# Attention turn in another order on three engines: two turned blocks behind the scores, both halves of u behind them

## The chip, the cores and the metric

One NeuronCore of one Trainium2 chip runs the whole program in one launch. The metric is the time of that launch on the device in microseconds; the median of several runs stands for a kernel. Engines in the profile: PE is TensorE (PEld its weight loads), DVE is VectorE, ACT is ScalarE, POOL is GpSimd, SP is SyncE, which issues most of the DMAs.

## The reference, cut to what matters

A macaron block on 32 sequences of 512 tokens, 256 wide, all float32: half a mixture-of-experts layer, single-head causal attention, and half a mixture-of-experts layer again, each on a layer-normalised input and added to the residual.

```python
def _L0_attn_ref(x, W_q, W_k, W_v, W_o):
    q = jnp.einsum('btd,ed->bte', x, W_q)
    k = jnp.einsum('btd,ed->bte', x, W_k)
    v = jnp.einsum('btd,ed->bte', x, W_v)
    scores = jnp.einsum('bqd,bkd->bqk', q, k) * scale
    scores = jnp.where(causal, scores, -jnp.inf)
    att = jax.nn.softmax(scores, axis=-1)
    y = jnp.einsum('bqk,bkd->bqd', att, v)
    return jnp.einsum('btd,ed->bte', y, W_o)

x = x + 0.5 * _L0_ffn_ref(_layernorm(x, axis=-1), ...)
x = x + _L0_attn_ref(_layernorm(x, axis=-1), ...)
x = x + 0.5 * _L0_ffn_ref(_layernorm(x, axis=-1), ...)
```

The expert layer (`_L0_ffn_ref`) normalises its rows, routes each of 8 experts to its 2048 best tokens, and runs two matrix products with a GELU between them; the change doesn't touch it.

## The kernel before

The program runs in stages that all engines end together: a scan over the tokens (first norm and router logits), routing and experts, the attention stage, routing and experts again. The change lies in the attention stage alone, in the functions `att_turn` of ScalarE (L771), VectorE (L1206) and TensorE (L1471). `att_turn` of GpSimd (L585) and of SyncE (L428) stay as they are.

A group is one sequence of 512 tokens, four tiles (q = 0 to 3) of 128. The stage is a pipeline over 32 groups: in turn c the engines work on group c (statistics of the first norm on VectorE, its factors on GpSimd), z = c-1 (its normalised rows zz and their float16 halves zr, which SyncE turns with four DMA transposes into zc), f = c-3 (u and v), a = c-4 (the attention of the group), r = c-5 (statistics and rows of the second norm, x2 to z2), d = c-6 (their float16 halves z2r, turned with four DMA transposes into z2c), and the router logits of the second norm (group c-6 on TensorE, evicted one turn later on VectorE). A step is left out when its group is not in 0 to 31, so the second norm's transposes and logits are there from turn 6 on. Every engine runs its steps in the order in which they are written, and semaphores join the engines, so the written order is the order of the work.

The products are of three float16 products each, with high and low halves of both sides (`split3`, L1263): ScalarE copies the high half out of PSUM or SBUF (`hi_half`, `pth`, the copies to zr and z2r), VectorE or GpSimd subtracts it for the low half (`lo_half`, `ptl`, L596, L589).

For the group a, `scores` (L1424) makes four score blocks q of 128 x 128(q+1) in PSUM banks 0 to 3, each ended by a mask product (L1433). `biases` (L1210) takes a block's row maximum, negated, on VectorE; `exponent` (L774) makes the probabilities pr and their row sums on ScalarE. `pt` (L1435) turns a block's probabilities on TensorE into bank 6 or 7, `pth` and `ptl` split them, and `values` (L1444) multiplies them with v into bank q; `residual` (L1194) scales that and adds the input. `u_part` and `v_part` (L1454, L1462) make the halves of u and v of the group f in banks 4 and 5; u and v use the same banks, so v's halves wait for u's low halves, and the next u waits for v's low halves. Bank 7 also holds the router logits, so `pt` of block 1 waits for their eviction (`group_logits`, L867).

The second norm's path: GpSimd's factors (L593), ScalarE's rows z2 (L819), in the next turn ScalarE's copy to z2r (L789), GpSimd's low half (L589), SyncE's four transposes to z2c (L438), and TensorE's logits at the end of the turn:

```python
                if on(l):
                    pe.wait_ge(s_ptl, TG * min(a + 1, NG))
                    pe.wait_ge(s_z2c, 16 * TG * (l + 1))
                    pe.wait_ge(s_lge, NG + l)
                    logit_products(7, z2c[:, l % 2, 0], z2c[:, l % 2, 1]).then_inc(s_lg, 1)
```

SyncE's turn has the order x in (c+2), x out (r), z2c transposes and z out (d), zc transposes (z).

Of the kernel before, what the change touches and what calls it, by code (L numbers as in the profile page):

```python
# [53 lines left out]
def macaron(nc, x, wq, wk, wv, wo_t, norm_w, router_t, router_b, fc1_t, fc1_b, fc2_t, fc2_b, out):  # L54
# [8 lines left out]
    TG = S // P  # L63
    NG = T // S
# [17 lines left out]
    WIDE = 8  # L82
# [16 lines left out]
    with ctx:  # L99
# [217 lines left out]
        def on(g):  # L317

            return 0 <= g < NG
# [290 lines left out]
        def _(act):  # L610
# [146 lines left out]
            def hi_half(ready, n, dst, done, k):  # L757
                act.wait_ge(ready, KD * n + (k + 1))
                copy(dst[:, k, :], bank(4 + k)).then_inc(done, 1)
# [11 lines left out]
            def att_turn(c):  # L771
                z, f, a, r, d = c - 1, c - 3, c - 4, c - 5, c - 6

                def exponent(q):  # L774
                    act.wait_ge(s_max, TG * a + (q + 1))
                    wait(act, s_ptp, TG * (a - 1) + (q + 1))
                    if q == 0:
                        wait(act, s_x2, TG * (a - 1))
                    act.activation(pr[:, q, 0:P * (q + 1)], bank(q)[:, 0:P * (q + 1)], ACT.Exp,
                                   bias=nbias[:, q:q + 1], scale=SCORE, accum_out=rsum[:, a % 2, q:q + 1]).then_inc(s_prob, 1)  # L780

                if on(a):
                    hi_half(s_v, a, v_flat_h[:, a % 2], s_vh, 1)
                    exponent(0)
                    exponent(1)
                if on(d):
                    act.wait_ge(s_z2, d + 1)
                    wait(act, s_z2c, 16 * TG * d)
                    copy(z2r[:, :, 0, :], z2[:, d % 2]).then_inc(s_z2h, 1)  # L789
                if on(a):  # L790
                    exponent(2)
                    exponent(3)
                if on(f):
                    hi_half(s_u, f, u_h, s_uh, 0)
                if on(a):
                    pth(a, 0)
                    pth(a, 1)
                if on(z):
                    act.wait_ge(s_scale, z + (NG // 2 + 1))
                    wait(act, s_zrl, z - 1)  # L800
                    rows(zz[:, z % 2], xin[:, z % WIDE], z % 2, (0, 1))
                if on(f):
                    hi_half(s_u, f, u_h, s_uh, 1)
                if on(a):
                    pth(a, 2)
                if on(z):
                    rows(zz[:, z % 2], xin[:, z % WIDE], z % 2, (2, 3)).then_inc(s_z, 1)
                if on(f):
                    hi_half(s_v, f, v_flat_h[:, f % 2], s_vh, 0)
                if on(a):  # L810
                    pth(a, 3)
                if on(z):
                    act.wait_ge(s_z, z + (NG + 1))
                    wait(act, s_zc, 16 * TG * z)
                    copy(zr[:, :, 0, :], zz[:, z % 2]).then_inc(s_zrh, 1)
                if on(r):
                    act.wait_ge(s_scale2, r + 1)
                    wait(act, s_zst[r % 2], 16 * (NG // 2) + 16 * (r // 2))
                    rows(z2[:, r % 2], x2[:, r % 2], 2 + r % 2, range(TG)).then_inc(s_z2, 1)  # L819

            for c in range(NG + DEPTH):
                att_turn(c)
# [7 lines left out]
        def _(dve):  # L830
# [375 lines left out]
            def att_turn(c):  # L1206
                f, a, r, l = c - 3, c - 4, c - 5, c - 7
                v, ring = a % 2, a % WIDE

                def biases(q):  # L1210
                    dve.wait_ge(s_s, TG * a + (q + 1))
                    if q == 0:
                        wait(dve, s_prob, TG * a)
                    link(dve.tensor_reduce(nmax[:, q:q + 1], bank(q)[:, 0:P * (q + 1)], AX.X, ALU.max, negate=True))
                    dve.tensor_scalar(nbias[:, q:q + 1], nmax[:, q:q + 1], SCORE, None, ALU.mult).then_inc(s_max, 1)

                if on(a):
                    biases(0)
                    lo_half(s_vh, a, v_flat_l[:, v], v_flat_h[:, v], s_vl, 1)
                    biases(1)  # L1220
                if on(r):
                    dve.wait_ge(s_x2, TG * (r + 1))
                    wait(dve, s_scale2, r - 1)
                    stats(x2[:, r % 2], 2 + r % 2).then_inc(s_mv2, 1)
                if on(a):
                    biases(2)
                    biases(3)
                if on(l):
                    group_logits(l, 7, NG)
                if on(f):  # L1230
                    lo_half(s_uh, f, u_l, u_h, s_ul, 0)
                if on(a):
                    ptl(a, 0)
                    ptl(a, 1)
                if on(f):
                    lo_half(s_uh, f, u_l, u_h, s_ul, 1)
                if on(a):
                    residual(a, 0, v, ring)
                    ptl(a, 2)
                    residual(a, 1, v, ring)  # L1240
                if on(f):
                    lo_half(s_vh, f, v_flat_l[:, f % 2], v_flat_h[:, f % 2], s_vl, 0)
                if on(a):
                    ptl(a, 3)
                if on(c):
                    dve.wait_ge(s_in[c % WIDE], 16 * (NG // WIDE + c // WIDE + 1))
                    wait(dve, s_scale, c + (NG // 2 - 1))
                    stats(xin[:, c % WIDE], c % 2).then_inc(s_mv, 1)
                if on(a):
                    residual(a, 2, v, ring)  # L1250
                    residual(a, 3, v, ring)

            for c in range(NG + DEPTH):
# [8 lines left out]
        def _(pe):  # L1262
# [208 lines left out]
            def att_turn(c):  # L1471
                f, a, l = c - 3, c - 4, c - 6
                if on(a):
                    for q in range(TG):
                        scores(a, a % 3, q)
                if on(f):
                    u_part(f, 0)
                if on(a):
                    pt(a, 0)
                    pt(a, 1)  # L1480
                if on(f):
                    u_part(f, 1)
                if on(a):
                    values(a, 0)
                    pt(a, 2)
                    values(a, 1)
                if on(f):
                    v_part(f, 0)
                if on(a):
                    pt(a, 3)  # L1490
                    values(a, 2)
                if on(f):
                    v_part(f, 1)
                if on(a):
                    values(a, 3)
# [5 lines that stand above are left out]
# [39 lines left out]
```

## Time and profile before

| what | us |
|---|---|
| median of 3 runs | 2226.8 (2223.19 to 2227.55) |
| the profiled execution | 2223.74 |
| its span, first to last instruction | 2222.0 |
| scan, first routing and experts | up to about 898 |
| attention stage | about 898 to 1435 |
| second routing and experts | from about 1435 |

The page of the profile, its busy times over the whole span: PE 1911.7 us (86%), PEld 1335.2 (60%), DVE 1414.2 (64%), ACT 1452.2 (65%), POOL 1253.7 (56%). All times are counted from the span's start. A row of a timeline has start and length in us, the engine, the line of the code, the operation, what it writes and reads, shapes, and in brackets the idle time of the engine before it with what ended it. A row of the table by stage gives a stretch and its length, the busy time (with the number of instructions) of PE, PEld, DVE, ACT and POOL, the granted TensorE clock as a share of full speed, the busy share of the DMA engines and their GB/s. SPq is SyncE's queue: the length is that of the issue. The start of a turn is taken as the first score product of its group.

### The profile page before, as it was taken

What the parts mean: (1) busy time and instruction counts of PE and PEld (TensorE: products, weight loads), DVE (VectorE), ACT (ScalarE), POOL (GpSimd) and SP (SyncE); (2) the same over time, 40 slices, a digit from 0 to 9 for tenths busy, and PEclk for the clock granted to TensorE, in tenths of its full rate; (3) what the DMA queues carried; (4) which work ended last, traced back from release to release, by engine and by line L of the source; (5) the groups of instructions that cost most, each with busy time, mean ns of one, the idle gap of its engine ahead of it and who ended that gap; (6) DMA issues with size and microseconds to landing.
All of it is one profiled execution on the core that took longest, in us unless ns stands there. A gap on an engine that the chain in (4) does not pass through costs nothing. (4 is left out here: it accounts for less than half of the span.)

```text
span 2222.0 us, 40995 instructions
## 1 busy us (share of the span) xinstructions
PE 1911.7 (86%) x14720; PEld 1335.2 (60%) x14720; DVE 1414.2 (64%) x4037; ACT 1452.2 (65%) x2800; POOL 1253.7 (56%) x1272
## 2 busy tenths in 40 slices
PE   5722899999999999599999999415999999999997
PEld 4621566666666666366667667302666666666665
DVE  7988765555555543377777777497765555555542
ACT  6954667666666666377777777355566766666764
POOL 4302487776776766354454454202787766767765
PEclk9555999999999999799999999757999999999999
DMA  8893455555655644468878776503455656646543
GB/s 300 289 309 113 113 100 113 97 104 97 104 106 97 102 68 59 99 145 181 175 167 183 174 167 144 144 0 76 108 101 116 103 91 115 105 85 120 84 65 44
DMA packets 423419, 275.56 MB, mean 124 GB/s; under 512 B 299056, under 2 KB 402480, under 8 KB 422960
## 3 DMA queue, kind: packets, MB, share of 16 engines
q1 hardware_dynamic: 365872, 205.65, 37.1%
q0 software_dynamic: 57344, 67.29, 20.6%
q8 instruction: 117, 1.92, 0.4%
q14 instruction: 86, 0.70, 0.1%
HBM read 120.76 MB, written 101.71 MB: 100 GB/s over the span
## 5 line engine op out<-in xcount | busy, mean ns | idle before, releaser
L1090 DVE SCALAR_TENSOR_TENSOR hid_l<-hf,hid_h 128x512 f16<-128x512 f32 x512 | 354.9, 697 | 441.0 <-ACT hid_h L614 437.6
L1266 PE MATMUL ps<-w_h,hid_h 128*128 128x256 f16 x2048 | 558.4, 273 | 0.0
L1267 PE MATMUL ps<-w_l,hid_h 128*128 128x256 f16 x2048 | 558.3, 273 | 0.0
L1268 PE MATMUL ps<-w_h,hid_l 128*128 128x256 f16 x2048 | 558.2, 273 | 0.0
L700 ACT ACTIVATE hf<-ps,b 128x512 f32<-128x512 f32 x512 | 346.8, 677 | 101.1 <-PE ps L1268 96.1
L538 POOL DMA_INDIRECT xe<-z_d,tok x256 | 271.0, 1058 | 250.5 <-DVE gate_at L1077 173.1
L1266 PE MATMUL ps<-xt,w_h 128*128 128x512 f16 x1024 | 391.3, 382 | 15.4 <-DMA xt<-xs 15.4
L1267 PE MATMUL ps<-xt,w_h 128*128 128x512 f16 x1024 | 391.1, 382 | 0.0
L1268 PE MATMUL ps<-xt,w_l 128*128 128x512 f16 x1024 | 390.9, 382 | 0.0
L614 ACT ACTIVATE ys<-yb,weight 128x256 f32<-128x256 f32 x256 | 128.1, 506 | 345.7 <-DVE yb L1108 336.8
L614 ACT ACTIVATE hid_h<-hf 128x512 f16<-128x512 f32 x512 | 322.4, 630 | 16.2
L548 POOL DMA_INDIRECT weight<-gate_d,gate_at x256 | 257.3, 1005 | 86.3 <-issue 76.8
L558 POOL DMA_INDIRECT x_d<-ys,tok x128 | 208.5, 1629 | 113.7 <-ACT ys L614 79.0
L558 POOL DMA_INDIRECT out<-ys,tok x128 | 208.0, 1625 | 114.3 <-ACT ys L614 80.2
L1266 PEld LDWEIGHTS ps<-w_h,hid_h 128*128 128x128 f16 x2048 | 200.4, 98 | 49.9 <-issue 0.3
L1267 PEld LDWEIGHTS ps<-w_l,hid_h 128*128 128x128 f16 x2048 | 200.4, 98 | 49.7 <-issue 0.3
L1268 PEld LDWEIGHTS ps<-w_h,hid_l 128*128 128x128 f16 x2048 | 200.4, 98 | 23.2
L1268 PEld LDWEIGHTS ps<-xt,w_l 128*128 128x128 f16 x1024 | 100.8, 98 | 122.9 <-issue 3.6
L1266 PEld LDWEIGHTS ps<-xt,w_h 128*128 128x128 f16 x1024 | 101.2, 99 | 111.1 <-DMA xt<-xs 15.9
L1108 DVE TENSOR_TENSOR yb<-ps,b_now 128x256 f32<-128x256 f32 x256 | 108.0, 422 | 91.8 <-PE ps L1268 91.5
L1267 PEld LDWEIGHTS ps<-xt,w_h 128*128 128x128 f16 x1024 | 100.8, 98 | 94.9 <-issue 2.7
L596 POOL TENSOR_TENSOR zr<-zz,zr 128x1024 f16<-128x1024 f32 x32 | 68.2, 2131 | 157.4 <-ACT zr L614 157.4
(256 smaller groups left out, 3763.4 us busy)
## 6 DMA issues: line engine op xcount, KB each, us to landing
w_st<-fc_t SPq DMA_DIRECT2D x32, 1024.0 KB, 5.9
xin<-x SPq DMA_DIRECT2D x32, 512.0 KB, 5.6
z_d<-zz SPq DMA_DIRECT2D x32, 512.0 KB, 4.1
xin<-x_d SPq DMA_DIRECT2D x32, 512.0 KB, 4.5
out<-x SPq DMA_DIRECT2D x32, 512.0 KB, 5.3
z_d<-z SPq DMA_DIRECT2D x32, 512.0 KB, 3.3
xe<-z_d,tok POOLq DMA_INDIRECT x256, 3.3
xt<-xs SPq DMA_TRANSPOSE x256
```

The costliest lines, as they stand in the source:

```text
L538: pool.indirect_dma_start(xe[:, n % 2, t, :], None, rows, bass.IndirectOffsetOnAxis(ap=tok[:, E % 3, k:k + 1].bitcast(U32), axis=0)).then_ ...
L548: pool.indirect_dma_start(weight[:, E % 3, k:k + 1], None, gate_d, bass.IndirectOffsetOnAxis(ap=gate_at[:, E % 3, k:k + 1].bitcast(U32), a ...
L558: pool.indirect_dma_start(acc, bass.IndirectOffsetOnAxis(ap=tok[:, E % 3, k:k + 1].bitcast(U32), axis=0), ys[:, n % 2, t, :], None, comput ...
L596: pool.tensor_tensor(zr[:, :, 1, :], zz[:, z % 2], zr[:, :, 0, :], ALU.subtract).then_inc(s_zrl, 1)
L614: return act.activation(dst, src, ACT.Copy, **kw)
L700: act.activation(hf[:, f % HF, :], bank(FC1[f % 3]), ACT.Gelu, bias=b1[:, e, f:f + 1], scale=1.0 / WS).then_inc(s_gelu, 1)
L1090: dve.scalar_tensor_tensor(hid_l[:, n % 2, f, :], hf[:, f % HF, :], HS, hid_h[:, n % 2, f, :], ALU.mult, ALU.subtract).then_inc(s_hl, 1)
L1108: dve.tensor_tensor(yb[:, n % 2, t, :], bank(4 + t % 2)[:, 0:D], b2_now[:, n // NC % 2], ALU.add).then_inc(s_yb, 1)
L1266: pe.matmul(dst, lh, rh, start=first, stop=False)
L1267: pe.matmul(dst, lh, rl, start=False, stop=False)
L1268: return pe.matmul(dst, ll, rh, start=False, stop=last)
```

## The change

It reorders steps within a turn on three engines. Nothing is added or removed. TensorE: blocks 0 and 1 are turned directly behind the scores, then both halves of u follow, values 0 and 1, blocks 2 and 3, half of v, values 2, the other half of v, values 3. ScalarE: three exponents, pth 0 and 1, the fourth exponent, the copy to z2r, both halves of u, one row tile of zz, pth 2 and 3, the other three tiles; the high half of v's second half moves from the head of the next turn into the rows of z2. VectorE: the eviction of the router logits moves behind the second maximum, all maxima and ptl 0 and 1 come before the statistics of x2, both low halves of u follow each other, ptl 2 and 3 too, and the low half of v's second half moves to before the last residual of its own turn.

```diff
--- before.py
+++ after.py
@@ -780,35 +780,30 @@
                                    bias=nbias[:, q:q + 1], scale=SCORE, accum_out=rsum[:, a % 2, q:q + 1]).then_inc(s_prob, 1)
 
                 if on(a):
-                    hi_half(s_v, a, v_flat_h[:, a % 2], s_vh, 1)
                     exponent(0)
                     exponent(1)
+                    exponent(2)
+                    pth(a, 0)
+                    pth(a, 1)
+                    exponent(3)
                 if on(d):
                     act.wait_ge(s_z2, d + 1)
                     wait(act, s_z2c, 16 * TG * d)
                     copy(z2r[:, :, 0, :], z2[:, d % 2]).then_inc(s_z2h, 1)
-                if on(a):
-                    exponent(2)
-                    exponent(3)
                 if on(f):
                     hi_half(s_u, f, u_h, s_uh, 0)
-                if on(a):
-                    pth(a, 0)
-                    pth(a, 1)
+                    hi_half(s_u, f, u_h, s_uh, 1)
                 if on(z):
                     act.wait_ge(s_scale, z + (NG // 2 + 1))
                     wait(act, s_zrl, z - 1)
-                    rows(zz[:, z % 2], xin[:, z % WIDE], z % 2, (0, 1))
-                if on(f):
-                    hi_half(s_u, f, u_h, s_uh, 1)
+                    rows(zz[:, z % 2], xin[:, z % WIDE], z % 2, (0,))
                 if on(a):
                     pth(a, 2)
+                    pth(a, 3)
                 if on(z):
-                    rows(zz[:, z % 2], xin[:, z % WIDE], z % 2, (2, 3)).then_inc(s_z, 1)
+                    rows(zz[:, z % 2], xin[:, z % WIDE], z % 2, (1, 2, 3)).then_inc(s_z, 1)
                 if on(f):
                     hi_half(s_v, f, v_flat_h[:, f % 2], s_vh, 0)
-                if on(a):
-                    pth(a, 3)
                 if on(z):
                     act.wait_ge(s_z, z + (NG + 1))
                     wait(act, s_zc, 16 * TG * z)
@@ -816,7 +811,11 @@
                 if on(r):
                     act.wait_ge(s_scale2, r + 1)
                     wait(act, s_zst[r % 2], 16 * (NG // 2) + 16 * (r // 2))
-                    rows(z2[:, r % 2], x2[:, r % 2], 2 + r % 2, range(TG)).then_inc(s_z2, 1)
+                    rows(z2[:, r % 2], x2[:, r % 2], 2 + r % 2, (0, 1))
+                if on(f):
+                    hi_half(s_v, f, v_flat_h[:, f % 2], s_vh, 1)
+                if on(r):
+                    rows(z2[:, r % 2], x2[:, r % 2], 2 + r % 2, (2, 3)).then_inc(s_z2, 1)
 
             for c in range(NG + DEPTH):
                 att_turn(c)
@@ -1216,38 +1215,37 @@
 
                 if on(a):
                     biases(0)
-                    lo_half(s_vh, a, v_flat_l[:, v], v_flat_h[:, v], s_vl, 1)
                     biases(1)
+                if on(l):
+                    group_logits(l, 7, NG)
+                if on(a):
+                    biases(2)
+                    biases(3)
+                    ptl(a, 0)
+                    ptl(a, 1)
                 if on(r):
                     dve.wait_ge(s_x2, TG * (r + 1))
                     wait(dve, s_scale2, r - 1)
                     stats(x2[:, r % 2], 2 + r % 2).then_inc(s_mv2, 1)
-                if on(a):
-                    biases(2)
-                    biases(3)
-                if on(l):
-                    group_logits(l, 7, NG)
                 if on(f):
                     lo_half(s_uh, f, u_l, u_h, s_ul, 0)
-                if on(a):
-                    ptl(a, 0)
-                    ptl(a, 1)
-                if on(f):
                     lo_half(s_uh, f, u_l, u_h, s_ul, 1)
                 if on(a):
                     residual(a, 0, v, ring)
                     ptl(a, 2)
+                    ptl(a, 3)
                     residual(a, 1, v, ring)
                 if on(f):
                     lo_half(s_vh, f, v_flat_l[:, f % 2], v_flat_h[:, f % 2], s_vl, 0)
-                if on(a):
-                    ptl(a, 3)
                 if on(c):
                     dve.wait_ge(s_in[c % WIDE], 16 * (NG // WIDE + c // WIDE + 1))
                     wait(dve, s_scale, c + (NG // 2 - 1))
                     stats(xin[:, c % WIDE], c % 2).then_inc(s_mv, 1)
                 if on(a):
                     residual(a, 2, v, ring)
+                if on(f):
+                    lo_half(s_vh, f, v_flat_l[:, f % 2], v_flat_h[:, f % 2], s_vl, 1)
+                if on(a):
                     residual(a, 3, v, ring)
 
             for c in range(NG + DEPTH):
@@ -1473,21 +1471,20 @@
                 if on(a):
                     for q in range(TG):
                         scores(a, a % 3, q)
-                if on(f):
-                    u_part(f, 0)
                 if on(a):
                     pt(a, 0)
                     pt(a, 1)
                 if on(f):
+                    u_part(f, 0)
                     u_part(f, 1)
                 if on(a):
                     values(a, 0)
+                    values(a, 1)
                     pt(a, 2)
-                    values(a, 1)
+                    pt(a, 3)
                 if on(f):
                     v_part(f, 0)
                 if on(a):
-                    pt(a, 3)
                     values(a, 2)
                 if on(f):
                     v_part(f, 1)
```

## Rows read from the trace of the kernel before

**Rows 1.** The table by stage: window, length, busy us by engine, clock, DMA.

```profile
961.70:1402.50 440.80, 408.55 (x3713) 299.92 (x3711) 341.80 (x1108) 333.83 (x746) 215.48 (x337) 1.00 0.77 167
...
930.00:1418.00 488.00, 446.95 (x4034) 328.31 (x4032) 376.77 (x1221) 365.95 (x817) 232.40 (x361) 1.00 0.74 162
1418.00:1430.00 12.00, 0.78 (x24) 0.72 (x24) 0.19 (x1) 3.13 (x5) 4.04 (x7) 0.50 0.40 100
```

**Rows 2.** The waits of PE from 930 to 1390; total us, times, longest.

```profile
PE ps L1441 <- DVE logits L870: 17.8, 27, 0.9
PE ps L1266 <- DVE pt_l L1191: 12.1, 30, 1.4
```

**Rows 3.** The PE timeline: first score product of turns 4, 6 and 35.

```profile
933.13 0.22 PE L1266 MATMUL ps<-zc,u_h 128*128 128x128 f16 x1
...
961.69 0.22 PE L1266 MATMUL ps<-zc,u_h 128*128 128x128 f16 x1
...
1402.54 0.22 PE L1266 MATMUL ps<-zc,u_h 128*128 128x128 f16 x1
```

**Rows 4.** The PE timeline of the turn from 1144.68; brackets: idle before, releaser.

```profile
1144.68 0.22 PE L1266 MATMUL ps<-zc,u_h 128*128 128x128 f16 x1
...
1148.10 0.22 PE L1433 MATMUL ps<-causal,ident_b 128*128 128x128 bf16 x1
...
1149.45 0.27 PE L1441 MATMUL ps<-ident,pr 128*128 128x128 f32 x1
...
1150.37 0.41 PE L1441 MATMUL ps<-ident,pr 128*128 128x128 f32 x2 [0.65 <-DVE logits L870]
...
1150.62 0.38 PE L1266 MATMUL ps<-zc,g_h 128*128 128x512 f16 x1
...
1152.41 0.28 PE L1266 MATMUL ps<-v_h,pt_h 128*128 128x256 f16 x1 [0.33 <-DVE pt_l L1191]
...
1159.08 0.17 PE L1300 MATMUL ps<-rw_h,z2c 128*128 128x8 f16 x1
...
1159.68 0.22 PE L1266 MATMUL ps<-zc,u_h 128*128 128x128 f16 x1
```

**Rows 5.** The ACT timeline of the same turn.

```profile
1147.36 1.05 ACT L614 ACTIVATE z2r<-z 128x1024 f16<-128x1024 f32 x1
...
1150.16 0.69 ACT L779 ACTIVATE pr<-ps,nbias 128x512 f32<-128x512 f32 x1
...
1150.84 0.59 ACT L614 ACTIVATE u_h<-ps 128x512 f16<-128x512 f32 x1
```

**Rows 6.** The POOL timeline of the same turn.

```profile
1148.48 2.12 POOL L589 TENSOR_TENSOR z2r<-z,z2r 128x1024 f16<-128x1024 f32 x1 [2.39 <-ACT z2r L614]
```

**Rows 7.** The SP timeline of this turn and of the turn from 1342.51.

```profile
1151.37 6.22 SPq L425 DMA_TRANSPOSE z2c<-z2r  x4
...
1348.46 5.17 SPq L425 DMA_TRANSPOSE z2c<-z2r  x4
```

**Rows 8.** The DVE timeline of the turn from 1144.68.

```profile
1149.26 0.68 DVE L1214 TENSOR_REDUCE nmax<-ps 128x1 f32<-128x512 f32 x1
1149.98 0.15 DVE L1215 TENSOR_SCALAR nbias<-nmax 128x1 f32<-128x1 f32 x1
```

**Rows 9.** The SP and PE timelines behind the last attention turn.

```profile
1418.24 5.12 SPq L425 DMA_TRANSPOSE z2c<-z2r  x4
...
1414.96 0.17 PE L1300 MATMUL ps<-rw_h,z2c 128*128 128x8 f16 x1 [0.80 <-issue]
...
1424.69 0.17 PE L1300 MATMUL ps<-rw_h,z2c 128*128 128x8 f16 x1 [8.98 <-DMA z2c<-z2r]
```

**Rows 10.** Tile z2c: last transpose of the turn from 1342.51, issue to landing.

```profile
L425 SPq DMA_TRANSPOSE z2c<-z2r x1: 1267/1267/1267, 1352.4 to 1352.4; - x1
...
DMA to landing us min/median/max: 4.0/4.0/4.0
```

**Rows 11.** The PE timeline of the last attention turn.

```profile
1408.23 0.41 PE L1441 MATMUL ps<-ident,pr 128*128 128x128 f32 x2 [1.94 <-DVE logits L870]
```

## The prediction

> **What bounds the kernel now.** I read the table by stage first. The change touches the attention stage alone. From the first to the last steady turn of it, TensorE is busy 408.55 of 440.80 us at a granted clock of 1.00 [rows 1], so the stage looks bound by TensorE, with 32 us of holes. The waits say where the holes are: 17.8 us before the transposes (L1441) that wait for VectorE's logits, 12.1 us before the value products that wait for pt_l [rows 2]. The starts of the score products give the length of a turn: 28.56 us for the first two turns, and (1402.54 - 961.69) / 29 = 15.20 us each for the 29 after them, in which the second norm also runs [rows 3]. The timeline of one turn places the holes. A half of u takes 1.29 (from 1148.10 to 1149.45, less 0.06 of the mask product). Counted from the turn's start at 1144.68, the first turned block follows u's first half at 4.77, the second comes at 5.69 where 4.77 + 0.12 = 4.89 was possible, and the first value product at 7.73 where 5.94 + 1.29 = 7.23 was possible; the logits start at 14.40 and the turn ends at 15.00 [rows 4]. So TensorE without waits needs 15.00 - 0.80 - 0.50 = 13.7 us, of which the logits are the last 0.6.
>
> A second chain runs beside this one. The logits read z2c, the second norm's rows after the DMA transposes, and scores of the next turn stand behind the logits on TensorE. ScalarE copies z2 to z2r at 2.68 [rows 5], GpSimd makes the low half from 3.80 to 5.92 [rows 6], SyncE issues four transposes, at 6.69 in this turn because earlier DMAs hold its queue, and at 5.95 in the turn from 1342.51, straight behind GpSimd [rows 7]. Landing to logits fits just inside 14.40. The mean of 15.20 against 15.00 says that it is late now and then.
>
> **The change, part by part.** No instruction is added or removed; all of it is order.
>
> TensorE's order: the first two turned blocks go directly behind the scores, then both halves of u. The two exponents they need end before the scores do, and the logits' eviction that held the second block moves ahead of the third maximum on VectorE, so the 0.80 goes. The values come behind 2 x 1.29 of u, in which ScalarE and VectorE split both blocks, so the 0.50 goes as well. Later steps (third and fourth block, v, values 2 and 3) I followed in the same way and found at most 0.1 of waiting. TensorE would reach the logits at 13.7 - 0.6 = 13.1.
>
> ScalarE's order: this is the step that counts. Before, the z2r copy stood behind the second exponent, at 2.68. Now it stands behind the fourth, with the first two pth between. Both pth are ready by about 4.1 and fit ahead of the fourth exponent. That exponent waits for the scores' last block, whose mask product starts at 3.42 and takes 0.22 [rows 4]; VectorE then needs 0.72 to the start of the bias and 0.15 for it [rows 8], and from the end of the bias it is 0.03 to the exponent and 0.68 more to ScalarE's next operation [rows 5]. With 0.04 from TensorE to VectorE (an estimate from that 0.03): 3.42 + 0.22 + 0.04 + 0.87 + 0.71 = 5.26. On VectorE the statistics of x2 move behind the maxima, which brings the reduce of the last block to 3.68 from 4.58 [rows 8], but the copy still comes 2.58 later than now.
>
> GpSimd follows: 5.26 + 1.12 (the step from copy start to its start, as now) = 6.38, and 2.12 of work gives 8.50. Its queue then runs the factors of the second norm 2.6 later, to about 10.5; ScalarE reads them only at 11.8, behind the zr copy, so nothing waits. The low half of zr stands behind these and starts at about 11.9, slightly sooner than now, since fewer things stand ahead of the zr copy on ScalarE.
>
> SyncE's order is unchanged: x in, x out, z2c, z out, zc. All but z2c are pulled by others and end early: walked through with the durations of now, the zc transposes end about 3.9 into the next turn and x in and x out by 5.1, so SyncE stands waiting from 5.1 and issues the first z2c transpose at 8.50 + 0.03 = 8.53.
>
> From that issue to the logits I take bounds from rows. The last group but one of the stage, with nothing beside it, needs 1424.69 - 1418.24 = 6.45 [rows 9]. In the turn from 1342.51 the fourth transpose is issued at 1352.4 and lands 4.0 later, so from 1348.46 it is 7.9, and 8.0 with the step to TensorE [rows 7, 10]. Below 6.45 I see nothing: four issues in a row, with three gaps, and one landing are in it. The new place is nearer to the lower row: x out is issued some 3.5 us ahead of z2c (8.5 less 5.1), not directly in front of it. I take 6.7, for some turns in which another transfer is in the way. The logits then start at 8.53 + 6.7 = 15.23, and the turn ends 0.61 later, at 15.84. TensorE, ready at 13.1, stands idle for 2.1 us in every turn. That is the new wait; behind it on TensorE are the next scores, and so the exponents, the next z2r copy and the next transposes. It closes a loop, and nothing hides it.
>
> Moved at no cost: the second half of v is evicted at the end of its own turn, not at the head of the next. By the same walk ScalarE does it at about 12.8 and VectorE at 13.8 to 14.5, and the value products that need it start at 6.4 of the next turn. VectorE's last residual ends at about 14.9, before the next scores. Their cover is TensorE's wait at the logits; were that gone, VectorE's end at 14.9 would hold the next maxima and a turn would be about 14.2, not 13.7.
>
> The sum: 29 turns x (15.84 - 15.20) = +18.6. The last attention turn has its logits at 12.42 now (1414.96 - 1402.54) [rows 3, 9] and at 15.23 then, +2.8; the tail behind it keeps its steps. The first two turns have no second norm and gain what TensorE's waits cost, 28.56 - 2 x 13.7 = 1.2. Together +20.2. The profiled execution took 2223.7 us (span 2222.0 and 1.7 around it): 2243.9. The median of the three runs lies 3.1 above it, so I forecast 2247.
>
> **A rule and a row.** The rows show the granted clock at 1.00 (the level of 2.4 GHz) from 930 to 1418, over waits of TensorE of up to 1.94 us, and at 0.50 (1.2 GHz) only in the stretch in which TensorE stood for 8.98 us waiting for z2c [rows 1, 9, 11]. The Trainium skill, page "TensorE: Matmul & The Clock Gate", section "HAM oscillation — how this bites in real kernels", says that a wait which returns in every step of a loop can throttle the clock again in every step. By the row the wait of 2.1 us costs itself alone; by the rule it could cost the next scores their speed as well, which is the fourth rival.
>
> **The rivals.** *The loop at its dearer end.* If the transposes meet other transfers as in the turn from 1342.51, issue to logits is 7.2 to 8.0. At 8.0 a turn is 8.53 + 8.0 + 0.61 = 17.14: 29 x 1.94 + 4.1 - 1.2 = +59, 2286 by the median. For it: the 4.0 of a landing in a turn without x in [rows 10]. Against it: the undisturbed group at 6.45 [rows 9].
>
> *Faster: TensorE keeps the turn.* If z2c landed by 13.1, the turn would be TensorE's 13.7 or VectorE's 14.2: 29 x 1.0 to 1.5 saved, 2182 to 2197 with the first two turns, say 2190. It decides at one point, whether the last transpose lands before TensorE ends the last value product. For it: TensorE is the busiest engine and both its waits vanish. Against: it needs the copy at 3.4 at the latest, and the fourth maximum alone ends at 4.36. The Trainium skill, page "Perfetto Trace Analysis", section "Identifying the Most-Contended Engine", says to optimise the engine with the highest occupancy first; by that rule this rival would win, and by the rows of the z2r chain it does not.
>
> *No change.* The order saves the holes and the loop gives them back in equal parts, 15.2 a turn: 2227. The loop would have to be 0.4 shorter than its undisturbed sum, 8.53 + 6.45 + 0.61 = 15.59.
>
> *The clock falls in each wait.* The scores, 3.64 to their end, would take twice as long, and the loop 3.4 more a turn: about 2345. The rows speak against it.
>
> **How the numbers follow.** The loop with issue to logits of 6.45 to 7.2: 0.62; its sum runs from 29 x 0.39 + 2.6 - 1.2 = +12.7 (2239.5) to 29 x 1.14 + 3.3 - 1.2 = +35 (2262). The dearer end, to 2286: 0.24. Faster: 0.06. No change: 0.05. The clock: 0.03. The range reaches 3 or 4 us below the first case, since the median may sit nearer to the profiled execution, and into the second: 2236 to 2279, some 0.8. A difference of 0.2% is about what a measurement of this kernel can tell from none; slower beyond it 0.89, within 0.05, faster 0.06.
>
> **What would show it.** In the profile after: the waits at L1441 for the logits and at L1266 for pt_l nearly gone; in their place TensorE idle some 2 us before L1300 in every turn, released by the DMA of z2c; the z2r copy at 5.3 of the turn, behind four exponents; GpSimd's low half to 8.5; SyncE waiting for GpSimd before z2c; turns of 15.6 to 16.4; a clock of 1.00. I am wrong if the logits follow the last values without a wait, if the turn is below 15.2, or if first issue to logits is not between 6.4 and 8.

## The result, and the profile after

The changed kernel takes 2282.3 us (median of 8 runs, 2281.08 to 2293.87) against 2226.56 (8 runs, 2223.19 to 2228.63) beside it: a recorded ratio of 1.0263, 95% interval 1.0245 to 1.0281 (the medians alone give 1.0250). That is 55.7 us slower. The forecast was +20, and the time lies 3 us above the range. The profiled execution took 2283.95 us, its span is 2282.2.

The table by stage of the kernel after (window, length, busy us by engine, then clock, DMA share, GB/s) answers to [rows 1]. Its first line is the 29 turns in which the second norm runs, the others are the scores of two single turns:

```profile
963.40:1456.10 492.70, 435.48 (x3713) 312.09 (x3711) 355.22 (x1113) 339.90 (x747) 216.43 (x337) 0.94 0.65 149
1249.11:1252.70 3.59, 3.59 (x35) 2.42 (x32) 1.83 (x7) 1.51 (x6) 0.31 (x2) 1.00 1.16 145
1095.62:1099.20 3.58, 3.58 (x29) 2.30 (x26) 1.47 (x6) 1.02 (x4) 0.31 (x2) 0.67 0.78 181
```

The same work (3713 products) takes 492.7 us, where [rows 1] has 440.80, and the granted clock is 0.94 instead of 1.00. In the turn from 1249.11 the scores run at full clock. In the turn from 1095.62 they start at the lower level (1.2 GHz), and 29 products are recorded in the stretch that holds 35 in the other.

The waits of the kernel after from 965 to 1456 (engine, line, releaser; total us, times, longest) answer to [rows 2]:

```profile
POOL z2r L589 <- ACT z2r L614: 218.1, 29, 13.5
...
PE ps L1298 <- issue: 51.8, 29, 3.4
...
PE ps L1264 <- DVE pt_l L1190: 5.5, 29, 0.4
```

The wait of TensorE's turned blocks (`pt`) for VectorE's logits is gone. The one for pt_l has fallen from 12.1 to 5.5 us, and what is left of it stands before the values of block 2. In their place TensorE waits before the logits of every turn, 51.8 us in 29 turns; the two waits of [rows 2] come to 29.9.

The timelines of the kernel after (start, us, engine, line, operation; in brackets the idle time before it) answer to [rows 3 to 8]. They show the turn from 1249.11 and, from the PE timeline, some starts of other turns:

```profile
963.39 0.22 PE L1264 MATMUL ps<-zc,u_h 128*128 128x128 f16 x1
...
1095.02 0.17 PE L1298 MATMUL ps<-rw_h,z2c 128*128 128x8 f16 x1 [1.44 <-issue]
...
1095.62 0.22 PE L1264 MATMUL ps<-zc,u_h 128*128 128x128 f16 x1
...
1100.72 0.22 PE L1431 MATMUL ps<-causal,ident_b 128*128 128x128 bf16 x1
...
1112.93 0.22 PE L1264 MATMUL ps<-zc,u_h 128*128 128x128 f16 x1
...
1248.50 0.17 PE L1298 MATMUL ps<-rw_h,z2c 128*128 128x8 f16 x1 [1.43 <-issue]
...
1249.11 0.22 PE L1264 MATMUL ps<-zc,u_h 128*128 128x128 f16 x1
...
1252.53 0.22 PE L1431 MATMUL ps<-causal,ident_b 128*128 128x128 bf16 x1
...
1254.38 1.04 ACT L614 ACTIVATE z2r<-z 128x1024 f16<-128x1024 f32 x1
...
1255.50 2.14 POOL L589 TENSOR_TENSOR z2r<-z,z2r 128x1024 f16<-128x1024 f32 x1 [6.00 <-ACT z2r L614]
...
1257.66 5.12 SPq L425 DMA_TRANSPOSE z2c<-z2r  x4
...
1264.12 0.17 PE L1298 MATMUL ps<-rw_h,z2c 128*128 128x8 f16 x1 [1.43 <-issue]
...
1264.73 0.22 PE L1264 MATMUL ps<-zc,u_h 128*128 128x128 f16 x1
...
1456.14 0.27 PE L1264 MATMUL ps<-zc,u_h 128*128 128x128 f16 x1
```

The turn from 1249.11 is the loop of the forecast: copy at 5.27, GpSimd from 6.39 to 8.53, first transpose at 8.55, logits at 15.01, turn 15.62. The turn from 1095.62 is the same turn with slow scores. Their last mask product starts at 5.10 instead of 3.42, and the turn takes 17.31, 1.69 more. In the mean the 29 turns take (1456.14 - 963.39) / 29 = 16.99.

The granted clock over the first 3.6 us of each of these turns is below 0.70 in 18 of the 29 and 1.00 in the other 11. In these 18 the last mask product starts late, by about 1.7 us in 16 of them and by 1.2 to 1.3 in two, 29 us in all. The rest of 16.99 - 15.62 = 1.37 a turn, 39.7 us, is 10 us, in turns in which z2c lands later than in the turn shown: first issue to logits takes 6.46 there and up to 8.4 in others. The starts at 1095.62 and 1249.11 have the same wait before them, 1.44 and 1.43.

### The profile page after: what moved, and what is told of

Read it like the earlier page. It is cut to its first block and busy times, and to the rows that moved or that the text cites. A ratio compares the mean times of both kernels' runs of the same rounds, so it can differ in the third digit from the quotient of the medians.

```text
span 2282.2 us, 40995 instructions
## 1 busy us (share of the span) xinstructions
PE 1939.7 (85%) x14720; PEld 1346.8 (59%) x14720; DVE 1427.8 (63%) x4037; ACT 1458.5 (64%) x2800; POOL 1256.1 (55%) x1272
## 5 line engine op out<-in xcount | busy, mean ns | idle before, releaser
L614 ACT ACTIVATE hid_h<-hf 128x512 f16<-128x512 f32 x512 | 322.4, 630 | 16.3
L589 POOL TENSOR_TENSOR z2r<-z,z2r 128x1024 f16<-128x1024 f32 x32 | 68.2, 2132 | 243.1 <-ACT z2r L614 243.1
L1264 PEld LDWEIGHTS ps<-xt,w_h 128*128 128x128 f16 x1024 | 101.3, 99 | 115.0 <-DMA xt<-xs 17.5
L779 ACT ACTIVATE pr<-ps,nbias 128x128 f32<-128x128 f32 (+3 forms) x128 | 67.6, 528 | 147.2 <-DVE nbias L1214 146.7
```

What stands on the lines that cost most here:

```text
L589: pool.tensor_tensor(z2r[:, :, 1, :], z2[:, d % 2], z2r[:, :, 0, :], ALU.subtract).then_inc(s_z2l, 1)
L614: return act.activation(dst, src, ACT.Copy, **kw)
L1264: pe.matmul(dst, lh, rh, start=first, stop=False)
```

## The experiments

My theory after the result was that the forecast's loop came as computed, and that TensorE's clock falling at the head of the turn made up the rest. The rival was that the DMA transposes, the loop's dearer end, account for the difference. Later runs ask what limits the turn once the loop is cut. All ratios are to the kernel before on the same chip; brackets are 95% intervals.

| kernel | median us | ratio | us a turn | turns with fallen clock |
|---|---|---|---|---|
| after | 2282.3 | 1.0263 [1.0245, 1.0281] | 16.99 | 18 |
| e4_before_z2r_late | 2285.0 | 1.0246 [1.0218, 1.0273] | 17.03 | 0 |
| e2_fill | 2257.4 | 1.0125 [1.0097, 1.0153] | 16.23 | 0 |
| e9_fill6 | 2257.1 | 1.0125 [1.0104, 1.0146] | 16.30 | 4 |
| e7_before_logits_later | 2222.8 | 0.9972 [0.9962, 0.9982] | 14.99 | 0 |
| e1_z2r_early | 2221.7 | 0.9966 [0.9952, 0.9980] | 15.04 | 5 |
| e5_z2r_mid | 2220.9 | 0.9964 [0.9949, 0.9979] | 15.08 | 3 |
| e10_xout_scalar | 2219.1 | 0.9966 [0.9953, 0.9978] | 14.83 | 4 |
| e8_early_x_behind | 2208.9 | 0.9906 [0.9882, 0.9931] | 14.51 | 0 |
| e3_logits_later | 2200.3 | 0.9875 [0.9849, 0.9901] | 14.26 | 0 |
| e6_both | 2200.0 | 0.9865 [0.9840, 0.9889] | 14.35 | 0 |
| e11_best | 2195.9 | 0.9852 [0.9834, 0.9871] | 14.01 | 0 |

The turn is the mean of the same 29 turns, from the starts of the score products.

### The clock: products that fill the wait

```diff
                     pe.wait_ge(s_ptl, TG * min(a + 1, NG))
+                    pe.wait_ge(s_lge, NG + l)
+                    for _ in range(16 if on(a) else 0):
+                        pe.matmul(bank(7)[:, D:2 * D], g_h[:, 0, 0:P], g_h[:, 0, :], start=True, stop=True)
                     pe.wait_ge(s_z2c, 16 * TG * (l + 1))
-                    pe.wait_ge(s_lge, NG + l)
```

> The changed kernel with 16 products of 128 x 256 more per turn on TensorE, in the wait before the logits, into a part of bank 7 that nobody reads: about 1.74 us of work in a wait of about 2 us. Theory A (the fallen clock in 18 of 29 turns costs 1.67 us each): the clock stays at 1.00, a turn takes 15.6 to 15.9 though TensorE has more to do, 2238 to 2254. Theory C (the lengthened turns come from transposes that land late, and the clock only goes along): nothing gained, 2276 to 2295.

The second dose has 6 in place of 16:

> The changed kernel with 6 fill products a turn in TensorE's wait before the logits, instead of 16 (their results are read by nothing). Sixteen of them ended 0.14 behind the fourth transpose's landing (15.06 against 14.92), which made a clean turn 15.77 instead of 15.62. Six end near 14.0, so about 0.8 of the wait is left, and nothing is pushed back. Clock theory (the speed of the next scores hangs on how long TensorE has stood still, and a shortened wait keeps it): granted clock 1.00 through the stage, clean turns of 15.62, 2250 to 2257 us. Rival (only a wait that is filled to its end helps): the clock falls in turns as in the changed kernel, 2265 to 2284 us. If the first fill worked through something else than the clock, the gain goes with the number of products: 2270 to 2276.

The first took 2257.4, 3 us above what the clock theory expected and 19 below the rival's lower end; the second 2257.1, at the upper end of the clock theory. The table by stage of the kernel with 16 products, the 29 turns but for a little at both ends:

```profile
963.00:1432.00 469.00, 453.44 (x4144) 343.45 (x4143) 354.04 (x1108) 338.70 (x744) 215.36 (x335) 1.00 0.68 156
```

The clock is 1.00 throughout, with over 400 products more than in the kernel after. The fill ends a little late: in the turn from 1092.48 its last product starts at 15.06, and the fourth transpose had landed at 14.95, so a turn without disturbance takes 15.77. That is 0.15 x 29 = 4 us lost to the fill itself. Within the 29 turns the gain is (16.99 - 16.23) x 29 = 22 us. These 4 and 3 us more of late landings than in the kernel after make it 29, which is what the slow starts cost; the rest of the 25 us lies outside these turns.

With 6 products the waits of TensorE and the table by stage (almost all of the 29 turns, then the scores of two turns) read:

```profile
PE ps L1298 <- DMA z2c<-z2r: 34.7, 28, 2.7
```

```profile
963.00:1432.00 469.00, 428.87 (x3844) 316.31 (x3843) 354.02 (x1111) 338.02 (x744) 216.15 (x337) 0.99 0.68 155
...
1239.45:1243.05 3.60, 3.60 (x36) 2.43 (x33) 1.83 (x7) 1.51 (x6) 0.33 (x2) 1.00 0.92 152
1337.99:1341.60 3.61, 3.61 (x26) 2.35 (x23) 1.12 (x5) 1.02 (x4) 0.00 (x0) 0.54 0.78 181
```

A wait of 0.75 is left in the undisturbed turns, about half of the 29, and they take 15.60. The clock falls in four turns only, and the waits before these are 1.75 to 2.4, where the transposes came late; three other waits, of 1.95 to 2.72, had no fall behind them. So the gain does not go with the number of products, and the wait need not be filled to its end. Within the 29 turns the gain is 20 us; the four falls that are left cost 6 and the landings 3 more than in the kernel after, 29 again. The clock theory is shown in both doses, and about 29 us of the 55.7 belong to it. What is left against 15.6 a turn are late landings, about 13 us in either kernel.

### The z2r copy by itself

One step of the change on the kernel before; the rest of the order stays as it was:

```diff
                 if on(a):
                     exponent(0)
                     exponent(1)
-                if on(d):
-                    ... copy(z2r ...)
+                    exponent(2)
+                    exponent(3)
+                if on(d):
+                    ... copy(z2r ...)
-                if on(a):
-                    exponent(2)
-                    exponent(3)
```

> The kernel before with one step of the change alone: ScalarE's copy to z2r behind the fourth exponent, all else in the old order. Theory A: the copy starts at 6.2 of the turn instead of 2.7, the loop is 6.17 + 1.12 + 2.12 + 0.03 + 6.45 + 0.61 = 16.5 undisturbed, TensorE (ready at 14.4) waits 1.5 before the logits: 2262 if the clock stays, up to 2315 if it falls in each turn. Theory B (the late copy matters little, the rest of the order costs): 2222 to 2235.

It took 2285.0, 23 us above the 2262 expected with the clock kept: this one step costs as much as the whole change. The timeline of the turn from 1236.60 in this kernel:

```profile
1242.77 1.04 ACT L614 ACTIVATE z2r<-z 128x1024 f16<-128x1024 f32 x1
...
1243.89 2.13 POOL L589 TENSOR_TENSOR z2r<-z,z2r 128x1024 f16<-128x1024 f32 x1 [6.12 <-ACT z2r L614]
...
1245.28 0.28 PE L1265 MATMUL ps<-v_h,pt_h 128*128 128x256 f16 x1 [1.27 <-DVE pt_l L1190]
...
1246.04 5.13 SPq L425 DMA_TRANSPOSE z2c<-z2r  x4
...
1252.52 0.17 PE L1299 MATMUL ps<-rw_h,z2c 128*128 128x8 f16 x1 [0.41 <-issue]
...
1253.12 0.22 PE L1265 MATMUL ps<-zc,u_h 128*128 128x128 f16 x1
```

The copy comes at 6.17, the first transpose at 9.44, the logits at 15.92, again 6.48 from issue to logits, and the turn is 16.52. In other turns issue to logits takes up to 7.6; that is 15 of the 23 us, and the rest is not accounted for. Here TensorE's wait is split over three places, and the clock stays at 1.00 in all 29 turns. So the whole change trades: its loop is 0.9 shorter (15.62 against 16.52), and its one long wait comes with the slow starts.

The opposite, in the changed kernel: the copy back behind the second exponent, or behind the third.

```diff
                     exponent(0)
                     exponent(1)
+                if on(d):
+                    ... copy(z2r ...)
+                if on(a):
                     exponent(2)
                     pth(a, 0)
                     pth(a, 1)
                     exponent(3)
-                if on(d):
-                    ... copy(z2r ...)
```

> The changed kernel with one step put back: ScalarE's copy to z2r stands behind the second exponent again, all else in the new order. Theory A (the late copy closes a loop through z2c that sets the turn): the copy starts at about 2.5 to 3.1 of the turn, z2c lands by 13, TensorE's wait before the logits is gone, the clock stays at 1.00 and a turn takes 13.7 to 14.3, set by TensorE or VectorE: 2183 to 2205. Theory B (the new order of TensorE and VectorE costs by itself): turns stay above 15.2, 2227 or more.

> The changed kernel with one step moved: the z2r copy stands behind the third exponent instead of the fourth. It should start at 3.8 of the turn (the third exponent ends at 3.69 now), GpSimd works from 4.9 to 7.0, the first z2c transpose is issued at 7.06, and by the undisturbed 6.45 the logits start at 13.5 and a clean turn is 14.1. Loop theory (the place of the copy sets the turn one to one): 14.1 to 15.0 a turn, 2195 to 2220 us, and no fallen clock, since TensorE stands for 0.4 us or less. Rival (the queue of SyncE is what ends last as soon as the copy is no longer late, as with the copy behind the second exponent): 14.9 to 15.3 a turn, 2217 to 2232 us.

2221.7 lies 17 us above what was expected of it, and 2220.9 lies one above the loop theory's end, inside the rival's range. In both, TensorE's wait before the logits was smaller and not gone (25.6 and 16.3 us in all, against 51.8), and the clock still fell in five and in three turns. Copies at 2.4 and 3.7 give the same time, but not in the same way. The timelines of GpSimd and SyncE in the turn from 1083.53 of the kernel with the copy behind the third exponent:

```profile
1088.33 2.13 POOL L589 TENSOR_TENSOR z2r<-z,z2r 128x1024 f16<-128x1024 f32 x1 [3.33 <-ACT z2r L614]
...
1089.79 0.51 SPq L434 DMA_DIRECT2D out<-x  x1
1090.49 6.02 SPq L425 DMA_TRANSPOSE z2c<-z2r  x4
```

The first z2c transpose is issued at 6.96, straight behind GpSimd, and so it is in 24 of the 29 turns: the copy still sets the start. But x out now stands right ahead, and issue to logits takes 6.6 to 8.7 in place of the 6.45 expected. With the copy behind the second exponent the queue holds z2c as well, in 21 of the 29 turns. The timeline of SyncE, with GpSimd's low half, in the turn from 1175.51 of that kernel:

```profile
1175.92 5.70 SPq L425 DMA_TRANSPOSE zc<-zr  x4
...
1179.18 2.13 POOL L589 TENSOR_TENSOR z2r<-z,z2r 128x1024 f16<-128x1024 f32 x1 [1.34 <-ACT z2r L614]
...
1181.67 0.58 SPq L421 DMA_DIRECT2D xin<-x_d  x1
1182.30 0.51 SPq L434 DMA_DIRECT2D out<-x  x1
1182.90 6.22 SPq L425 DMA_TRANSPOSE z2c<-z2r  x4
```

GpSimd is done at 1181.31, and SyncE starts z2c at 1182.90, behind zc, x in and x out. The four issues take 6.22 there, and 5.12 in the kernel after with SyncE waiting. In these turns the queue has become what ends last.

### What the queue holds

On the kernel with the early copy, x in and x out go behind the second norm's transposes:

```diff
-                if on(c + 2):
-                    x_in(c + 2)
-                if on(r):
-                    ... sp.dma_start(group(outf, r), x2[:, r % 2]) ...
                 if on(d):
                     ...
                     sp.dma_start(group(z_d, d), z2[:, d % 2]).then_inc(s_zst[d % 2], 16)
+                if on(c + 2):
+                    x_in(c + 2)
+                if on(r):
+                    ... sp.dma_start(group(outf, r), x2[:, r % 2]) ...
```

> The changed kernel with the z2r copy behind the second exponent and, on SyncE, x in and x out moved from ahead of the z2c transposes to behind them and z out. With the copy early alone, z2c's first issue came at 5.7 to 7.6 of the turn, behind zc, x in and x out, and the turn was 15.04. If the queue's order is what held it, the first issue comes at 5.0 to 6.5, the fourth transpose lands by 11.5 to 13.2, and the turn is TensorE's 13.7 to 14.2: 2182 to 2200 us. If the queue's total (eight transposes at 1.3, three other DMAs at 0.6, 12.2 us) or the landing times set it whatever the order, 14.6 to 15.2 a turn, 2210 to 2227 us.

The first took 2208.9, between the two theories. The timeline of SyncE at the turn from 1166.91 of that kernel:

```profile
1166.17 1.05 SPq L439 DMA_DIRECT2D out<-x  x1
1167.32 7.29 SPq L425 DMA_TRANSPOSE zc<-zr  x4
1174.71 5.15 SPq L425 DMA_TRANSPOSE z2c<-z2r  x4
```

Now z2c is issued in 5.15 but starts at 7.80 of the turn. The four zc transposes behind x out take 7.29 to issue, against the 5.1 of four transposes with nothing ahead of them. The order only chooses which transposes stand behind the plain DMAs.

The second takes x out off SyncE:

```diff
-                if on(r):
-                    ... sp.dma_start(group(outf, r), x2[:, r % 2]) ...
...
+                    act.wait_ge(s_x2, TG * (r + 1))
+                    act.dma_start(group(outf, r), x2[:, r % 2]).then_inc(s_x2st[r % 2], 16)
```

> The kernel with the early z2r copy and x in behind the z2c transposes, with x out taken off SyncE: ScalarE issues it ahead of the second norm's rows. The transfers are the same, the queue is another. If SyncE's one queue is what held the first z2c transpose at 6.7 to 7.6 of the turn (zc behind z out, x in and x out), it is issued at 5.7 to 6.5 now, turns are 13.7 to 14.2 and the time 2188 to 2200 us. If the transfers themselves are the limit whatever queue they stand in, 14.4 to 14.7 a turn, 2204 to 2214. If the issue on ScalarE costs more than SyncE gains, over 2214.

At 2219.1 it is in the range of the third case, but the rows show another reason than the issue's 0.4 us on ScalarE. The first z2c transpose is issued at 5.7 to 6.8 of the turn, nearly as the queue theory says, and yet the turn grows from 14.51 to 14.83, in part by four slow starts. The timeline of the turns from 1139.37 and 1154.60, with the rows of tile z2c on landing (the first from two transposes, the third and fourth of their turn, the second from one, the fourth):

```profile
1145.62 5.13 SPq L425 DMA_TRANSPOSE z2c<-z2r  x4
...
1149.89 0.39 ACTq L813 DMA_DIRECT2D out<-x  x1
...
1160.28 5.11 SPq L425 DMA_TRANSPOSE z2c<-z2r  x4
...
1165.13 0.38 ACTq L813 DMA_DIRECT2D out<-x  x1
```

```profile
DMA to landing us min/median/max: 2.5/3.5/4.4
...
DMA to landing us min/median/max: 2.6/2.6/2.6
```

In the first of these turns x out starts 0.4 after the fourth transpose, which lands after 4.4 us, and the turn takes 15.23. In the second it starts 1.0 after it, the landing takes 2.6, and the turn is 13.67, TensorE's own. In the kernel before, the first z2c transpose of the turn from 1144.68, right behind x out in SyncE's own queue, took 5.3 us to land. The Trainium skill, page "DMA: Bandwidth & Descriptors", section "Rules for kernel authors", says that spreading DMAs over several issuing engines gains no bandwidth, since they share the same engines, and saves issue time alone. This pair of turns agrees, with 4.4 against 2.6 us.

The other turns fit for the most part. Up to the turn from 1287.20 the fourth transpose lands in 2.5 to 2.8 us where x out starts 0.9 or more behind it, and in 4.0 to 5.2 where it starts 0.7 or less behind it or ahead of it. In three later turns the landing takes 3.9 to 4.2 though x out starts 1.0 to 1.7 behind. So x out is the likely cause in most turns; no run moves it alone.

### The loop cut: logits one turn later

```diff
-DEPTH = 7
+DEPTH = 8
...
-                f, a, l = c - 3, c - 4, c - 6
+                f, a, l = c - 3, c - 4, c - 7
```

VectorE's eviction of them, and the wait for bank 7 that goes with it, move by a turn in the same way. Applied to the kernel after, to that with the copy early as well, and to the kernel before:

> The changed kernel with the late copy kept, but the second norm's logits made one turn later on TensorE and evicted one turn later on VectorE (one turn more at the end), so that they read what landed a turn before. Theory A: the loop is cut, no wait before the logits, a turn takes 13.7 to 14.3, 2183 to 2208. Theory C (the DMA queue itself can't carry eight transposes and three transfers in less than 15 us): turns of 15.2 or more, 2227 and above, with SyncE's issues back to back.

> The changed kernel with both remedies: the z2r copy behind the second exponent, and the logits of the second norm one turn later. If the loop through the logits is the only thing that the early copy serves, this equals the kernel with later logits alone, 2198 to 2206 us (14.03 in most turns). If the late turns left there (14.2 to 15.9) come from the late copy and the transposes behind it, the turn is 13.7 to 14.0 throughout and the time 2185 to 2197. If a busier SyncE or the two later exponents cost more than that, over 2206.

> The kernel before with one step moved: the logits of the second norm and their eviction one turn later. Nothing of the new order is in it. It cuts the chain from z2c to the next scores, and leaves TensorE the waits inside the turn (0.80 for bank 7, 0.50 for pt_l). If these waits set the turn before, it stays at 15.0, and 2215 to 2226 us follow; the new order is then worth 15.0 - 14.0 = 1 us a turn, some 25 us, by the side of the changed kernel with later logits (2200). If the arrival of z2c set the turn before, this kernel gains as much as that one and comes to 2195 to 2208, and the new order is worth nothing by itself.

The waits of TensorE in the kernel after with this one edit, from 965 to 1375:

```profile
PE ps L1264 <- DVE pt_l L1190: 9.2, 29, 0.7
PE ps L1264 <- DVE u_l L1186: 2.6, 4, 1.2
```

The wait at the logits is gone, and so are the slow starts; 2200.3 is inside its expectation, and 17 of the 29 turns take 14.02 or 14.03. With the early copy in addition, 2200.0, nothing is gained in time, but the turns differ. Undisturbed ones take 13.67 instead of 14.03, as TensorE no longer waits for pt_l in them. More turns are disturbed, because the early copy itself has to wait until the transposes of the turn before have landed and z2r is free. The waits of ScalarE there with the early copy (from 965 to 1380), then with the late one (from 965 to 1375):

```profile
ACT z2r L614 <- DMA z2c<-z2r: 20.6, 22, 1.7
...
ACT z2r L614 <- DMA z2c<-z2r: 5.9, 6, 1.8
```

On the kernel before, 2222.8, the other order keeps its holes in the PE timeline:

```profile
1143.54 0.22 PE L1266 MATMUL ps<-zc,u_h 128*128 128x128 f16 x1
...
1149.24 0.41 PE L1441 MATMUL ps<-ident,pr 128*128 128x128 f32 x2 [0.65 <-DVE logits L870]
1151.27 0.28 PE L1266 MATMUL ps<-v_h,pt_h 128*128 128x256 f16 x1 [0.33 <-DVE pt_l L1191]
...
1158.54 0.22 PE L1266 MATMUL ps<-zc,u_h 128*128 128x128 f16 x1
```

All but two of its turns take 15.0. So the new order is worth 2222.8 - 2200.3 = 22 us once nothing waits for z2c; the change bought that and lost it with its own copy step.

In the longer turns left with the late copy (up to 15.9) it is this wait that lengthens them. With x out issued by ScalarE, by the same edit as above, on the kernel with the later logits:

> The changed kernel with the second norm's logits one turn later (2200 us, 14.26 a turn in the mean, 14.03 in 18 of 29 turns) and x out issued by ScalarE. If the turns over 14.03 come from SyncE's queue, the mean falls to 14.0 to 14.1 and the time to 2192 to 2197 us. If they come from the transfers or from elsewhere, 2197 to 2204; if the issue lengthens ScalarE's turn, over 2204.

```profile
965.53 0.22 PE L1263 MATMUL ps<-zc,u_h 128*128 128x128 f16 x1
...
1371.68 0.22 PE L1263 MATMUL ps<-zc,u_h 128*128 128x128 f16 x1
```

These two starts from the PE timeline give 406.15 / 29 = 14.01, and 2195.9 us, inside the first case of its expectation, is the fastest kernel here. Its interval overlaps with that of the kernel without the ScalarE step, so the step shows in the turns (14.01 against 14.26) and not surely in the time.

## Why the prediction was right or wrong

**Right: the holes.** Both of TensorE's waits in [rows 2] went from their places, as followed through in the forecast. The first two turns gained 0.5 (28.07 against 28.56), not 1.2. Of later steps the forecast had "at most 0.1 of waiting"; the wait for pt_l before the values of block 2 is there in every turn, and without the loop TensorE takes 14.03 and not 13.7. In the loop this cost nothing: with logits that start at 15.01 it left a wait of 1.43 where the forecast had 2.1.

**Right: the loop.** Copy 5.27 (forecast 5.26), GpSimd to 8.53 (8.50), first issue 8.55 (8.53), TensorE's wait at the logits in every turn. The copy step alone, put into the kernel before, shows that this is where the loss comes from.

**Sized with a small miss: issue to logits.** I took 6.7. Undisturbed turns measured 6.46, the lower bound from [rows 9], and a turn 15.62 instead of 15.84. Other turns were longer: the 11 turns at full clock average 16.06. By the division of the result, late landings are 10 us, where the 0.22 between 15.84 and 15.62 allowed for 6.4. That is +4.

**Wrong: "By the row the wait of 2.1 us costs itself alone".** This is the step that failed. It rested on [rows 11], one wait of 1.94 in one turn without a fall of the clock. In the kernel after, a wait of about 1.4 us or more stands before the logits of every one of the 29 turns, and 18 of these turns started their scores at half the clock, at about 1.7 a time: 29 us that the sum had at zero. With the 4 of the landings this is the gap between the forecast turn and the measured one, (16.99 - 15.84) x 29 = 33 us. Between the profiled executions the gap is 40 (2283.95 against the 2243.9 of the sum): 1.0 more is in the last attention turn, which starts slow as well and has its logits at 16.23 instead of 15.23, 0.7 in the first two turns, and 5 lie outside these turns and stay unexplained. Both doses of fill made the kernel faster by 25 us by keeping the clock. The rival that named the mechanism had a chance of 0.03 and a price of 3.4 in all turns. It erred the other way: the clock came back within the scores, so each fall cost half of that, and 11 turns had none. A rival of a fall in some turns, at a bounded price, was not among my cases. The time lies close to the 2286 of the loop at its dearer end, but by coincidence: issue to logits reached 8.0 in two of the 29 turns.

The Trainium skill's rule on waits in a loop (page "TensorE: Matmul & The Clock Gate", section "HAM oscillation — how this bites in real kernels") was weighed in the forecast and set aside for one row. The trace after agrees with it in 18 turns and not in 11.

**The faster rival's condition was not enough.** It asked for the copy at 3.4 at the latest. With the copy at 2.4 the turn was 15.04, since in most turns SyncE's queue and the transfers beside z2c then came last. Only the later logits, which take z2c off the path, brought TensorE near 13.7: 14.03 in most turns, and 13.67 in undisturbed turns with the early copy besides. VectorE's steps and their order are the same in those two kernels, so its end, from which I worked out 14.2, does not hold the turn there.

For this rival I cited the Trainium skill, page "Perfetto Trace Analysis", section "Identifying the Most-Contended Engine", by TensorE's matmul time. The section judges TensorE's headroom by MFU (its share of peak arithmetic) and by the busy share of its weight loads. In [rows 1] the weight loads (PEld) are 299.92 of 440.80 us, less than VectorE's 341.80, so by that measure the rule did not favour this rival as plainly as I wrote.

**Open.** Why the clock falls after one wait of 1.44 and holds after another of 1.43 is not settled. What delays single transposes in the kernel after is not either; that a meeting with x out does so is likely from the rows of the kernel with x out on ScalarE, and not isolated.

## What to carry to other kernels

When a reorder moves one small step of a side chain, follow that chain to the engine that waits for it; here one copy moved by 2.6 us closed a loop that cost more than the new order gained. If the busiest engine gets a new wait in every turn, price the lower clock behind it too, in some of the turns, even where a single wait of that length did no harm. The remedy was to take the consumer off the loop (the logits a turn later), not to hurry the producer, which passed the end to the DMA queue and its transfers.

## What the runs showed of the hardware

- The same wait of TensorE came before a start at full clock (1.43, then 1.00) and before a start at the lower level (1.44, then 0.67 over the scores). Where the kernel before with a late copy split its waits, up to 2.1 us at one place and up to 1.4 at the logits, no turn started slow.
- Six products, started 0.11 us apart and put into a wait of 1.4, cut the slow starts from 18 to 4 and made the kernel faster by 25 us, though they compute nothing that is read.
- In single turns, four transposes are issued in 5.12 us with SyncE waiting before them, in 6.22 right behind x in and x out, and in 7.29 behind z out, x in and x out.
